# Attention and mixture-of-experts layer: the routed tokens in three groups (6, 6, 4 batches) instead of two, zeros stored in long rows

## The diff under test

The batches are routed in groups of 6, 6 and 4. A group has 2 x 12 + 7 = 31, 31 and 23 slots, 85 in all. Group 0 is routed in iteration 14 and group 1 in iteration 15; group 2's routing stands between the first shared chunks and, in three pieces, behind tiles 4, 7 and 10. Three shared chunks stand ahead of the tiles and five behind them; combines of five chunks stand among the tiles (four before). The zeros come from the upper half of XF, cleared by GpSimd in iteration 0, and each partition writes one contiguous row of 10 to 12 slots (5 to 6 KB) where it wrote 512 bytes at a time; eight stores, two each in iterations 1, 2, 9 and 10. GpSimd waits for them in iteration 11, before it writes tokens into that half.

```diff
-NG = 2
-GT = NT // NG
-GB = NB // NG
-SLOTS = 2 * GT + NE - 1
+GB = (6, 6, 4)
+NG = len(GB)
+GT = tuple(b * TT for b in GB)
+SLOTS = tuple(2 * t + NE - 1 for t in GT)
+NTILES = sum(SLOTS)
+TRIPLES = [(g, j, min(TRI, SLOTS[g] - j)) for g in range(NG) for j in range(0, SLOTS[g], TRI)]
-SH1 = 5
+SH1 = 3
+EARLY = 5
...
+        ZEROS = XF[:, NB * S // 2:NB * S]
+        xz_v = [a.rearrange("(p j) d -> p (j d)", p=P) for a in xs]
+        ZERO_PARTS = [(g, SLOTS[g] * n // m, SLOTS[g] * (n + 1) // m) for g, m in ((0, 3), (1, 3), (2, 2)) for n in range(m)]
+        ZERO_AT = {1: ZERO_PARTS[0:2], 2: ZERO_PARTS[2:4], 9: ZERO_PARTS[4:6], 10: ZERO_PARTS[6:8]}
+        ROUTE_AT = {NB - 2: 0, NB - 1: 1}
...
-                if isinstance(i, int) and NBUF * 3 <= i < NBUF * 4:
-                    per = SLOTS // NBUF
-                    for g in range(NG):
-                        sp.dma_start(xs_v[g][:, (i - 9) * per:(i - 8) * per, :],
-                                     zero[:, :].rearrange("p (o d) -> p o d", o=1).broadcast_to([P, per, D])).then_inc(zero_st, 16)
+                if isinstance(i, int) and i in ZERO_AT:
+                    sp.wait_ge(zeros_ok, 1)
+                    for g, lo, hi in ZERO_AT[i]:
+                        sp.dma_start(xz_v[g][:, lo * D:hi * D], ZEROS[:, 0:(hi - lo) * D]).then_inc(zero_st, 16)
...
+                if not dyn and i - 3 == NB // 2:
+                    pool.wait_ge(zero_st, 16 * len(ZERO_PARTS))
                 if dyn or i >= 3:
                     keep_tokens(i - 3)
...
+                if not dyn and i == 0:
+                    pool.memset(ZEROS, 0.0).then_inc(zeros_ok, 1)
             run(pool, iteration)
             keep_tokens(NB - 1)
-            for n in range(13, 2 * GT):
+            for n in range(13, 2 * GT[0]):
                 scatter(0, n)
-            scatter_ready(1)
-            for n in range(2 * GT):
-                scatter(1, n)
+            for g in range(1, NG):
+                scatter_ready(g)
+                for n in range(2 * GT[g]):
+                    scatter(g, n)
...
-                if isinstance(i, int) and i == NB - 2:
+                if isinstance(i, int) and i in ROUTE_AT:
                     dve.wait_ge(lo_ok, NB)
                     dve.wait_ge(hi_ok, NB)
-                    route_top(0)
-                    route_weights(0)
+                    route_top(ROUTE_AT[i])
+                    route_weights(ROUTE_AT[i])
...
-                if isinstance(i, int) and i == NB - 2:
-                    route_counts(0, PM)
+                if isinstance(i, int) and i in ROUTE_AT:
+                    route_counts(ROUTE_AT[i], PM)
...
-                if isinstance(i, int) and i == NB - 2:
+                if isinstance(i, int) and i in ROUTE_AT:
                     dve.wait_ge(pv_ok, (NB - 2) * G)
-                    route_slots(0)
+                    route_starts(ROUTE_AT[i])
+                    route_slots(ROUTE_AT[i])
+                    route_owners(ROUTE_AT[i])
...
-            route_top(1)
             shared(0)
-            route_weights(1)
+            route_top(2)
             shared(1)
-            route_counts(1, RM)
+            route_weights(2)
+            route_counts(2, RM)
...
+            COMBINE_AT = ([SLOT0[1] + 14 + 7 * c + 2 * k for c in range(GT[0] // CT) for k in range(2)]
+                          + [SLOT0[2] + 14 + 5 * c + 2 * k for c in range(EARLY - GT[0] // CT) for k in range(2)])
...
-                if i == 0:
-                    route_slots(1)
-                if i >= SLOTS + 22 and i % 2 == 0 and i < SLOTS + 22 + 16:
-                    n = (i - SLOTS - 22) // 2
-                    combine(n // 2, n % 2)
+                if i == 4:
+                    route_starts(2)
+                if i == 7:
+                    route_slots(2)
+                if i == 10:
+                    route_owners(2)
+                if i in COMBINE_AT:
+                    combine(COMBINE_AT.index(i) // 2, COMBINE_AT.index(i) % 2)
             for c in range(SH1, NCH):
                 shared(c)
                 if c > SH1:
                     residual(c - 1)
+                if c > EARLY:
+                    combine(c - 1, 0)
+                    combine(c - 1, 1)
             residual(NCH - 1)
-            for c in range(NCH // 2, NCH):
-                for k in range(2):
-                    combine(c, k)
+            for k in range(2):
+                combine(NCH - 1, k)
```

More of the change, by code:

```diff
@@ L25 @@
 NEX = NE + 1
-NG = 2
-GT = NT // NG
-GB = NB // NG
-SLOTS = 2 * GT + NE - 1
+GB = (6, 6, 4)
+NG = len(GB)
+GT = tuple(b * TT for b in GB)
+GT0 = tuple(sum(GT[:g]) for g in range(NG))
+GTX = max(GT)
+SLOTS = tuple(2 * t + NE - 1 for t in GT)
+SLOT0 = tuple(sum(SLOTS[:g]) for g in range(NG))
+SLX = max(SLOTS)
+NTILES = sum(SLOTS)
+TILE_GROUP = [g for g in range(NG) for _ in range(SLOTS[g])]
 TRI = 3
-NTR = SLOTS // TRI
-NTILES = NG * SLOTS
-SH1 = 5
+TRIPLES = [(g, j, min(TRI, SLOTS[g] - j)) for g in range(NG) for j in range(0, SLOTS[g], TRI)]
+TILE_AT = [(k, m) for k, (_, _, n) in enumerate(TRIPLES) for m in range(n)]
+SH1 = 3
+EARLY = 5
 CH = 512
@@ L49 @@
 C_FULL = C_ONES + P
-C_SLOT = C_FULL + GT
-C_LATER = C_SLOT + SLOTS
+C_SLOT = C_FULL + GTX
+C_LATER = C_SLOT + SLX
 C_ALL = C_LATER + NE
@@ L99, in layer_kernel @@
         GE = sb("GE", [P, NT, NE])
[L100 to L103, removed]
+        GW = sb("GW", [P, NT, 2])
+        SLOT = sb("SLOT", [P, NT, 2], mybir.dt.int32)
+        EID = sb("EID", [1, NTILES], mybir.dt.int32)
         up_raw = sb("up_raw", [P, NEX, 2 * F])
@@ L130, in layer_kernel, with route_buffers @@
         temps = rcs[:, :, :, :].rearrange("p c n t -> p (c n t)")
[L132 to L135 removed]
         LEAD = NE
[L137 to L138 removed]
+        def route_buffers(g):
+            n, big = GT[g], GTX * NE
+            tiles_ = [temps[:, k * big:k * big + n * NE].rearrange("p (t e) -> p t e", t=n) for k in range(5)]
+            size = (LEAD + GTX) * NE
+            scans = [temps[:, 5 * big + k * size:5 * big + k * size + (LEAD + n) * NE]
+                     .rearrange("p (t e) -> p t e", t=LEAD + n) for k in range(2)]
+            return tiles_, scans
         def wide(g):
[L141 removed]
+            return vx_flat[:, TT * H * 32:2 * TT * H * 32] if g < 2 else ut_flat
         ps = ctx.enter_context(nc.psum_tensor("ps", [P, 8, 512], F32))
@@ L307, in _, with tiles_through @@
             run(sp, iteration)
+            def tiles_through(k):
+                return sum(n for _, _, n in TRIPLES[:k + 1])
             def load(k):
-                if k % NTR == 0:
-                    sp.wait_ge(sc_st[k // NTR], 16 * 2 * GT)
+                g, j, n = TRIPLES[k]
+                if j == 0:
+                    sp.wait_ge(sc_st[g], 16 * 2 * GT[g])
                 if k >= 2:
-                    sp.wait_ge(tx_ok, TRI * (k - 1))
-                sp.dma_start(XS[:, k % 2, :, :], xs_v[k // NTR][:, TRI * (k % NTR):TRI * (k % NTR + 1), :]).then_inc(xs_ld[k % 2], 16)
+                    sp.wait_ge(tx_ok, tiles_through(k - 2))
+                sp.dma_start(XS[:, k % 2, 0:n, :], xs_v[g][:, j:j + n, :]).then_inc(xs_ld[k % 2], 16)
             def save(k):
-                sp.wait_ge(tde_ok, TRI * (k + 1))
-                sp.dma_start(ys_v[k // NTR][:, TRI * (k % NTR):TRI * (k % NTR + 1), :], YS[:, k % 2, :, :]).then_inc(ys_st[k % 2], 16)
+                g, j, n = TRIPLES[k]
+                sp.wait_ge(tde_ok, tiles_through(k))
+                sp.dma_start(ys_v[g][:, j:j + n, :], YS[:, k % 2, 0:n, :]).then_inc(ys_st[k % 2], 16)
             for g in range(G):
@@ L325, in _ @@
             load(1)
-            for k in range(NG * NTR):
-                if k + 2 < NG * NTR:
+            for k in range(len(TRIPLES)):
+                if k + 2 < len(TRIPLES):
                     load(k + 2)
@@ L330, in _ @@
                     save(k - 1)
-            save(NG * NTR - 1)
+            save(len(TRIPLES) - 1)
             def store(c):
-                if SH1 <= c < NCH // 2:
+                if SH1 <= c < EARLY:
                     sp.wait_ge(yr_ok, c + 1)
@@ L345, in _ @@
         def _(pool):
-            pool.memset(zero[:, :], 0.0).then_inc(setup_pool, 1)
             pool.memset(VX[:, :, :, :, :], 0.0).then_inc(setup_pool, 1)
-            pool.wait_ge(setup_pool, 2)
+            pool.wait_ge(setup_pool, 1)
             pool.memset(VX[:, :, :, :, DH:DH + 1], 1.0).then_inc(setup_pool, 1)
@@ L376, in scatter_ready @@
                 pool.wait_ge(slot_ok, g + 1)
-                pool.wait_ge(keep_ok, (g + 1) * GB)
-                pool.wait_ge(zero_st, 16 * 2 * NBUF)
+                pool.wait_ge(keep_ok, sum(GB[:g + 1]))
+                pool.wait_ge(zero_st, 16 * len(ZERO_PARTS))
             def gather(g, n):
[L382 to L385, removed]
+                t, k = GT0[g] + n // 2, n % 2
+                if t >= NY and k == 0 and t % CT == 0:
+                    pool.wait_ge(cb_ok, 2 * ((t - NY) // CT) + 2)
```

(104 more changed lines are left out.)

63 lines of the change are left out of this document (33 added, 30 removed).

## What the kernel has to compute

```python
x = L0_attn_x                                   # (16, 256, 128)
x = x + attention(layernorm(x))                 # rope, softmax over 256 keys, 16 heads of 8
n = layernorm(x); xf = n.reshape(-1, 128)       # 4096 tokens
gates = sigmoid(xf @ Wg)                        # 8 experts
vals, idx = top_k(gates, 2); vals = vals / vals.sum(-1)
w = zeros((T, 8)).at[arange(T)[:, None], idx].add(vals)
shared = silu(xf @ Ws1) * (xf @ Ws3) @ Ws2      # 128 -> 256 -> 128
h = silu(einsum('td,edf->tef', xf, We1)) * einsum('td,edf->tef', xf, We3)
routed = einsum('tef,efd,te->td', h, We2, w)
out = x + (shared + routed) / 3
```

## Baseline

| | |
|---|---|
| time, median of 3 runs | 563.02 us (559.42 to 564.3) |
| the profiled execution | 558.53 us, its span 556.7 us |
| granted TensorE clock, mean of the span | 0.925 |
| busy: TensorE / VectorE / ScalarE / GpSimd | 84% / 70% / 52% / 62% |
| chain that ended last, shares of the span | PE 20%, POOL 11%, issue 6%, DVE 2%, DMA 1% |
| routed tile in the steady stage: first matmul to first matmul | 1.45 us |
| one scatter or gather on GpSimd, start to start | 1.27 or 1.25 us |
| first gather of the second group / last routed tile's up matmuls | 508.71 / 502.52 us |
| routing of the first group on VectorE, three pieces in iteration 14 | 5.9, 1.9 and 4.5 us |
| zero stores xs<-zero | 6 of 832 KB, median 6.4 us from issue to landing |

### Profiler output for the unedited kernel

One profiled execution on the slowest core, in us unless ns is written; L12 is line 12 of the kernel. 1 busy time (PEld: TensorE's weight loads), 2 busy tenths in 40 slices (PEclk: granted clock), 3 DMA queues, 4 the chain that ended last, 5 costly groups with the idle time before them and its releaser, 6 DMA issues. The chain is left out here.

```text
span 556.7 us, 12163 instructions
## 1 busy us (share of the span) xinstructions
PE 469.6 (84%) x3582; PEld 364.4 (65%) x3582; DVE 388.8 (70%) x988; ACT 287.8 (52%) x701; POOL 343.9 (62%) x535
## 2 busy tenths in 40 slices
PE   4689999999999999799798697698799999999400
PEld 3356777667767776567575564367799999996300
DVE  5588999988898888489599772445665655794331
ACT  2017676776677666467466385322355555553000
POOL 4787668767777677468377027671677037743773
PEclk9759999999999999799899799699899999999855
DMA  5522211322233127266312001111255335544222
GB/s 149 138 53 59 55 37 33 87 60 67 52 87 85 37 58 177 72 170 156 87 33 58 1 9 44 37 53 57 82 146 145 108 104 138 144 115 123 72 71 66
DMA packets 61862, 46.29 MB, mean 83 GB/s; under 512 B 7408, under 2 KB 57840, under 8 KB 61808
## 3 DMA queue, kind: packets, MB, share of 16 engines
q1 hardware_dynamic: 57712, 37.22, 26.2%
q0 software_dynamic: 4096, 8.40, 5.3%
HBM read 15.97 MB, written 16.52 MB: 58 GB/s over the span
## 5 line engine op out<-in xcount | busy, mean ns | idle before, releaser
L763 DVE TENSOR_REDUCE MX<-ps 128x2 f32<-128x512 f32 x256 | 169.0, 685 | 37.1 <-PE ps L1031 34.1
L517 ACT ACTIVATE PR<-ps 128x512 f32<-128x512 f32 x256 | 146.3, 595 | 82.3 <-PE ps L1048 81.0
L1031 PE MATMUL ps<-KZ,QK 96*128 96x512 f32 x256 | 121.2, 480 | 14.3 <-DVE MX L763 9.4
L1048 PE MATMUL ps<-QK,KZ 104*128 104x256 f32 x512 | 115.8, 311 | 10.7 <-DMA QK<-MT 9.2
L1048 PEld LDWEIGHTS ps<-QK,KZ 104*128 104x128 f32 x512 | 92.0, 194 | 43.1 <-issue 17.5
L386 POOL DMA_INDIRECT PR<-ys,SLOT x64 | 62.3, 973 | 53.6 <-issue 32.1
L417 POOL TENSOR_SCALAR KZ<-QK,cst 128x256 fp32r<-128x256 f32 x192 | 88.7, 477 | 0.0
L1285 PE MATMUL ps<-tok,VX 128*128 128x128 f32 x624 | 83.6, 278 | 5.3 <-DVE VX L948 5.3
L369 POOL DMA_INDIRECT xs<-XN,SLOT x64 | 62.4, 976 | 32.2 <-issue 18.8
L1285 PEld LDWEIGHTS ps<-tok,VX 128*128 128x128 f32 x624 | 77.0, 194 | 5.8 <-DVE VX L948 5.8
L1031 PEld LDWEIGHTS ps<-KZ,QK 96*128 96x128 f32 x256 | 51.7, 203 | 31.5 <-DVE MX L763 13.5
(11 more groups left out here) (113 smaller groups left out, 651.3 us busy)
## 6 DMA issues: line engine op xcount, KB each, us to landing
QK<-HL SPq DMA_DIRECT2D x192, 64.0 KB, 2.1
xs<-zero SPq DMA_DIRECT2D x6, 832.0 KB, 6.4
HL<-xs SPq DMA_DIRECT2D x26, 192.0 KB
ys<-late SPq DMA_DIRECT2D x26, 192.0 KB
up_raw<-in_w_up SPq DMA_DIRECT2D x9, 256.0 KB, 2.7
out<-X SPq DMA_DIRECT2D x8, 256.0 KB, 2.7
dn_raw<-in_w_down SPq DMA_DIRECT2D x9, 128.0 KB, 2.6
QK<-MT SPq DMA_DIRECT2D x64, 8.0 KB
```

The lines of the kernel that those rows point to most:

```text
L517: act.activation(PR[:, h % 8, :, :], ps[:, SB + (pb + h) % 3, :].rearrange("p (a t) -> p a t", a=TT), ACT.Exp, scale=SCALE).then_inc(ex_ok, 1)
L763: dve.tensor_reduce(MX[:, qt, 2 * hp:2 * hp + 2], ps[:, SA + u % 2, :].rearrange("p (h k) -> p h k", h=2), op=ALU.max, axis=AX.X).then_inc ...
L1031: mm(ps[:, SA + u % 2, :], QK[0:KA, pa, 0, g, qt * P:(qt + 1) * P], KZ[0:KA, pa, g, j:j + 2, :], start=True, stop=True).then_inc(sa_ok, 1)
L1048: last = mm(ps[:, SB + (pb + h) % 3, kt * S:(kt + 1) * S], KZ[0:KB, pb, g, j, kt * P:(kt + 1) * P], QK[0:KB, pb, 0, g, :], start=True, sto ...
```

## Expected

The prediction took a chain, not one engine, to set the end. Its terms, -4 +2 -8 -2 +10 -17, summed to -19 us, giving 544 us, between 536 and 555.

## Measured

New time over old: 0.949, so faster.

The changed kernel takes 534.11 us (median of 4, 531.88 to 535.47) where the kernel before took 563.16 us (median of 4): a ratio of 0.949, 95% interval 0.943 to 0.955. In a later comparison, beside 11 executions of the kernel before (median 559.43 us), it took 535.91 us: a ratio of 0.957 (0.952 to 0.961). The longest of these 11 (563.57 us) was a slow one and is left out of the ratio; the other ten lie between 554.89 and 563.12 us. The trace of the changed kernel in the first comparison has a span of 533.7 us, 23.0 us less than that of before.

The account below looks back on a forecast made before the run.

Parts of the forecast that it names:

- the term of the zero stores: Attention iterations: stores cost about 8.6 us; new ones, in longer rows and four iterations, cost half, saving 4 us.
- the routing in iteration 15: End of attention: second group routed ahead of the last batch's normalisation, estimated to put 4 us on the path.
- The tail: Behind the tiles: five shared chunks outlast sixteen gathers, last combine 18 us sooner, 17 with a slip in the pipeline.
- a smaller first group: Routing of the first group: costs VectorE less, 12 tiles for 16, about 2 us.
- The way to the first tile: Behind attention: eleven scatters and three shared chunks left ahead of the first routed tile, 8 us saved.
- Seven more tiles: Tile stage: 85 tiles instead of 78, at 1.45 us of a steady tile, cost 10 us.
- the split routing: Among the tiles: spreading the last routing steps over three tiles saves perhaps 2 us.
- The claim that TensorE and not GpSimd sets it: Tail: sixteen gathers end some 24 us after 505.32, five chunks 27 us after, so TensorE sets it.

## Review

### Why the prediction missed its range

The prediction was a sum by stages, -19 us from 563 us, so 544 us with a range down to 536. The direction was right, and so was the sign of every term that it named; the time, 534.1 us, fell outside the range. Two steps failed: the term of the zero stores, which was put at less than half of what it measured (4 us for 9.2), and the base that the sum was subtracted from, a median of 563.0 us where the trace that the terms were read from was of an execution of 558.5 us. Either of them put right would have brought the time into a range of the same width. With every stage as the traces show it the sum is -23 us, which gives 540 us from that base. Of the further 6 us, 4.5 are the base and 1.4 lie in the changed kernel, whose traced execution (535.5 us) was longer than its median.

That the sum of the stages is off by only 4 us is in part luck: zero stores, scatters, tiles and tail together gave 9.5 us more than predicted, and the routing in iteration 15 and the start took back 5.5 us more.

**Main cause of the gain.** The main cause is the smaller first and last groups, which take scatters and gathers off the path (27.4 us, together with the order of the shared chunks that goes with them); the zero stores add 9.2 us. In detail, the path is shorter in three places: the tail behind the routed tiles by 17.7 us, since 16 gathers stand behind the last tile and not 32; the way from attention's end to the first tile by 9.7 us, since 11 scatters stand there and not 19; and iterations 9 to 13 by 9.2 us through the zero stores. Against that stand 6.1 us of tiles, 4.6 us of routing in iterations 14 and 15 and 2.9 us at the start. The tail's gain is the groups': with two groups of eight batches and all else as changed, the kernel took 556.2 us, with a tail of 51.2 us, and with three groups but five chunks ahead and three behind, as before, the tail was 31.9 us. The gain ahead of the first tile needs the groups and the order together: the way there was 35.8 us with two groups and three chunks ahead, 33.8 us with three groups and five chunks ahead, and 24.0 us with both changes.

**The term that was mis-sized: the zero stores.** The zero stores share SyncE's queue with the row maxima of the scores, transfers of 8 KB that TensorE waits for. The prediction read their cost rightly, 8.6 us in three iterations, and then said that half of it would stay, an estimate without a row behind it. More than all of it went: iterations 9 to 13 are 9.2 us shorter by the traces, 7.2 us of it in TensorE's wait for these transfers (8.6 us before, 1.4 us now). With the old stores put back alone the kernel took 545.0 us, and the same five iterations 101.3 us where they now take 91.8. The row length does most of it: with long rows in the old place these iterations took 94.4 us. In the same 4 us of iteration 9, with the DMA engines fully busy, they moved 283 GB/s with stores in 512-byte rows and 403 GB/s with rows of 3.5 to 4 KB. TensorE's wait for the row maxima's transfers behind the stores fell from 8.4 us (old stores) to 3.1 us (long rows), and to 1.4 us with the stores spread out too. The Trainium skill, DMA: Bandwidth & Descriptors, section Queues, rings and completion order, says that each DMA engine takes the descriptors of one issuing queue in ring order; the wait of the row maxima behind the stores agrees with that, though a part of it comes earlier, as SyncE itself issues them late: in iteration 9 of the kernel before they were ready at 218.83 us and issued from 221.17 us. The Trainium skill, DMA: Bandwidth & Descriptors, section Specifications, gives 512 bytes as the least transfer for line rate; by that rule the old rows were long enough already, and the 283 against 403 GB/s say that they were not, so here the measurement decides.

**The base.** The prediction took the differences from a trace and subtracted them from the median of three executions, 563 us. That is the highest of the three medians of before: in two later comparisons it was 560.5 us (9 executions) and 559.4 us (11), and ten single executions of the latter reach from 554.9 to 563.1 us, the shortest at the highest mean granted clock (0.931) and the longest at the lowest (0.914). Trace against trace the change is 23.0 us, and beside 11 executions of before 23.5 us; the 29 us of the first comparison need no further mechanism, as single executions of before scatter by more than the 6 us that lie between. Why the four of the first comparison were longer (median 563.2 us) was not tried.

**The routing in iteration 15.** Predicted: 4 us on the path, less 2 us for a smaller first group. Measured: 4.6 us in all. With two groups of eight batches, and so no routing in iteration 15, the stretch took 50.9 us, as before. The smaller first group gave back about 1.1 us, by TensorE's wait for VectorE while iteration 14 routes, before and in the changed kernel:

```profile
309.45 0.77 PE L1031 MATMUL ps<-KZ,QK 96*128 96x512 f32 x1 [6.04 <-DVE MX L763]
```

```profile
302.05 0.76 PE L1091 MATMUL ps<-KZ,QK 96*128 96x512 f32 x1 [4.94 <-DVE MX L813]
```

So iteration 15 itself cost some 5.7 us (an estimate from these rows: 4.6 + 1.1). The routing holds up VectorE ahead of the last normalisations: TensorE sat idle for 3.19 us, GpSimd for 5.68 us, and TensorE came back at the lower clock. TensorE's timeline in the changed kernel (the first line is the count of the routes, the others are 16 products of probabilities and values each):

```profile
328.77 0.71 PE L1070 MATMUL ps<-rcs,cst 128*128 128x96 f32 x2 [3.19 <-DVE late L861]
...
329.84 1.94 PE L1061 MATMUL ps<-PR,VX 128*32 128x256 f32 x16
...
334.96 1.07 PE L1061 MATMUL ps<-PR,VX 128*32 128x256 f32 x16
```

and GpSimd's, in the same kernel:

```profile
340.19 0.72 POOL L373 TENSOR_TENSOR rstd<-veps,halves 128x2 f32<-128x2 f32 x1 [5.68 <-DVE nmean L684]
```

The same 16 products take 1.94 us right behind the idle time, at a granted clock of 0.50 (328.7 to 332 us), and 1.07 us later, at 1.00 (335 to 342 us). Between 325 and 342 us the mean granted clock is 0.80, where the same stretch of before (332 to 349 us) has 0.95. The price of the wait here is the wait and the lower of the two clock levels (1.2 GHz) behind it; the prediction's 4 us spoke of no clock.

**The way to the first tile.** Predicted 8 us, measured 9.7. With 11 scatters in the way, three chunks ahead are better than five (other numbers were not tried): with five, the first tile came 9.8 us later, and the tail gave back 1.8 us of that.

**The tiles.** Seven more tiles at 1.45 us were predicted as 10 us and the split routing as 2 us back; measured 6.1 us. TensorE's wait for VectorE's weight copies fell from 5.3 us (before) to 1.9 us, and it was 2.1 us with the routing split in the same way and two groups, so the split gave 3.4 us where 2 were predicted. The steady tile still takes 1.45 us.

**The tail.** Predicted 17 us, measured 17.7. The claim that TensorE and not GpSimd sets it held: the last combine follows the last residual directly, 5 us behind the end of the last gather. With five chunks ahead and three behind the gathers set it, and VectorE waited 6.8 us for them.

**What stays open.** The start of the changed kernel, up to iteration 9, is 2.9 us longer than in the one trace of before. It is so with the old stores put back (203.7 us) and in the kernel before with the new stores alone (203.5 us), and these two kernels share no main part of the change. All seven other traces lie between 203.5 and 204.4 us, so the one trace of before may have been short by chance: its mean granted clock from 39 to 60 us is 0.97, that of the others 0.85 to 0.92. That it was chance is not shown, as no second trace of before was taken.

### What to carry to other kernels

When work is split into groups so that one group's transfers hide behind another's compute, the last group's transfers are the exposed tail and the first group's the exposed head: an uneven split with a small last group gained 17.7 and 9.7 us here for 6.1 us of extra, part-empty tiles and 4.6 us of an extra routing. Other splits, an even one into three among them, were not tried. Filler work that can go on either side of the main stage belongs where the transfers are longest, and has to be placed anew when the groups change: two chunks ahead of the tiles cost 9.8 us here and gave back 1.8 us behind them, but with the old groups the new order, with the later routing steps that go with it, lost 3.5 us. A bulk store that shares a queue with small transfers on the path costs what it delays them; write it in long contiguous rows first (6.9 us here), and spread it second (2.8 us).

### What the runs showed that was not expected

- Row length: with the DMA engines fully busy in both, stores in 512-byte rows moved at 283 GB/s and in rows of 3.5 to 4 KB at 403 GB/s, in the same iteration.
- SyncE was held too: a weight load issued behind two stores of 832 KB in 512-byte rows took it 3.46 us, behind two of 640 and 704 KB in long rows 0.98 us.
- A wait of 3.19 us on TensorE in iteration 15 was followed by matmuls that took 1.94 us where the same 16 take 1.07 us at full clock.
- The kernel before scatters from execution to execution together with its mean granted clock: 554.9 us at 0.931, 558.5 to 559.4 us at 0.919 to 0.925, 561.1 to 563.1 us at 0.914 to 0.920. With the new stores alone four executions lay within 1.7 us (0.925 to 0.928).
